# First three expert tiles from one-hot products, and two experts' weights split on GpSimd during attention

## What was changed

Three tiles, the first of experts 0, 1 and 2, no longer come through device memory. GpSimd splits each normalized row into a high and a low part (`pair_rows`), VectorE makes a 0/1 matrix per group that says which token stands in which of the 3 x 128 slots (`find_early`), and TensorE multiplies the two, group by group, into three PSUM banks (`dispatch`), from which VectorE and ScalarE copy the operands (`take_dispatched`). The rows are still scattered, and the tiles still loaded, for the shares and the row numbers. `w1` of experts 0 and 1 is split by GpSimd during attention into memory of its own; that memory also holds `w2` of these two experts, where `w2` of four was loaded early before. The order of the last groups' routing on TensorE, VectorE and ScalarE is another, with fewer filler matmuls (`hold_clock`), and the table of the extra tiles is made in the second tile.

```diff
-AHEAD = 4
+AHEAD = 2
+EARLY = 3
+RECORD = 2 * DF + FCH * D
...
-REPEATS = ((0, 1, 2), (3, 4, 5), (6, 7))
+REPEATS = ((0, 1), (2,), (3,), (4, 5), (6, 7))
...
+        biases.close()
+        rowpair = pool(ctx)("rowpair", [GTOK, GROUPS, 2 * D], F32R)
+
+        ahead = ExitStack()
+        pool(ahead)("ahead", [128, AHEAD, RECORD])
...
+        weights = sb("weights", [128, E, RECORD])
+        w1hi = weights[:, :, 0:2 * DF].bitcast(F32R).rearrange("p e (i f) -> p e i f", i=2)
+        w2s = weights[:, :, 2 * DF:RECORD].rearrange("p e (k c) -> p e k c", k=FCH)
...
+                if e < AHEAD:
+                    sp.wait_ge(gp_w1_high, e + 1)
+                else:
+                    sp.wait_ge(ac_w1_high, e - AHEAD + 1)
                 batch = [e in b for b in REPEATS].index(True)
...
+            attention_over(sp)
+            load_w2(AHEAD)
...
 
-            for j in range(3):
+            for j in range(2):
                 load_tile(j)
-            for e in REPEATS[1]:
-                repeat_high(e)
-            for j in range(3, NS):
+            repeat_high(2)
+            for j in range(2, 4):
                 load_tile(j)
-            for e in range(AHEAD, E):
+            load_w2(AHEAD + 1)
+            repeat_high(3)
+            for j in range(4, NS):
+                load_tile(j)
+            for e in range(AHEAD + 2, E):
                 load_w2(e)
...
+            def dispatch(g):
+
+                n = group(g)[1]
+                pe.wait_ge(gp_pair, 2 * (g + 1))
+                pe.wait_ge(dv_onehot, g + 1)
+                pe.wait_ge(ac_heads, GROUPS)
+                pe.wait_ge(dv_windows, 2 * GROUPS)
+                pe.wait_ge(ac_keys_turned, GROUPS)
+                for bank, pair in ((3, rowpair[0:n, g, 0:HEAD]), (6, rowpair[0:n, g, HEAD:2 * HEAD]), (7, rowpair[0:n, g, 2 * HEAD:3 * HEAD])):
+                    last = pe.matmul(ps[bank][:, 0:EARLY * SLOTS], pair, onehot[0:n, g, :], start=(g == 0), stop=(g == GROUPS - 1),
+                                     skip_group_check=True)
+                last.then_inc(pe_dispatched, 1)
...
-            hold_clock(ps[3], 6)
+            dispatch(0)
+            pe.wait_ge(dv_h2, GROUPS - 1)
+            project_out(GROUPS - 1)
+            dispatch(1)
+            x2_turn(GROUPS - 2)
+            places(GROUPS - 3)
+            logits(GROUPS - 2)
+            dispatch(2)
+            turn_combine(range(4))
+            places(GROUPS - 2)
+            output_biases(range(4))
+            x2_turn(GROUPS - 1)
+            dispatch(3)
+            logits(GROUPS - 1)
+            hold_clock(ps[2], 2)
+            dispatch(4)
             places(GROUPS - 1)
             pe.wait_ge(dv_both, 2 * GROUPS)
-            pe.matmul(ps[0][0:1, 0:E], ones[0:GTOK, 0:1], run[:, GROUPS, :], start=True, stop=True).then_inc(pe_counts, 1)
-            output_biases(range(4))
+            pe.matmul(ps[0][0:1, 500:500 + E], ones[0:GTOK, 0:1], run[:, GROUPS, :], start=True, stop=True).then_inc(pe_counts, 1)
+            hold_clock(ps[2], 2)
+            dispatch(5)
             turn_combine(range(4, GROUPS))
-            hold_clock(ps[3], 3)
-            output_biases(range(4, GROUPS))
-            hold_clock(ps[3], 6)
-
-
 
             def turn_tokens(j):
 
                 pe.wait_ge(xs_in[j % NS], 16 * (j // NS + 1))
-                if j >= 2:
...
-                pe.wait_ge(ac_x_high, j + 1)
-                pe.wait_ge(dv_x_low, j + 1)
+                if j < EARLY:
+                    pe.wait_ge(ac_dispatched, min(j, 1) + 1)
+                    pe.wait_ge(dv_dispatched, min(j, 1) + 1)
+                else:
+                    pe.wait_ge(ac_x_high, j - EARLY + 1)
+                    pe.wait_ge(dv_x_low, j - EARLY + 1)
+                b = j % EARLY
                 for c in range(2):
                     if j >= 1:
...
+                if j == 0:
+                    output_biases(range(4, GROUPS))
+                    pe.wait_ge(dv_first, 4)
+                    pe.wait_ge(dv_places, GROUPS)
+                if 1 <= j <= E:
...
+            def find_early(g):
+
+                n = group(g)[1]
+                for e in range(EARLY):
+                    ins = ve.tensor_scalar(onehot[0:n, g, e * SLOTS:(e + 1) * SLOTS],
+                                           const("place")[0:n, e * SLOTS:(e + 1) * SLOTS],
+                                           slot[0:n, g, e:e + 1], both[0:n, g, e:e + 1], ALU.is_equal, ALU.mult)
+                ins.then_inc(dv_onehot, 1)
...
+            find_early(DIRECT - 1)
+            residual(GROUPS - 1)
+            take_places(GROUPS - 3)
+            shares(GROUPS - 3)
+            send_kept(GROUPS - 3)
+            combine(GROUPS - 3)
+            route_direct(GROUPS - 2)
+            find_early(GROUPS - 3)
+            attention_over(ve)
+
...
+            take_places(GROUPS - 2)
+            for g in range(4):
+                add_bias(g)
             route_direct(GROUPS - 1)
+            find_early(GROUPS - 2)
+            take_places(GROUPS - 1)
+            find_early(GROUPS - 1)
+            shares(GROUPS - 2)
+            send_kept(GROUPS - 2)
...
+            def take_dispatched(tiles):
+
+                count = (tiles.stop - tiles.start) * SLOTS
+                cols = slice(tiles.start * SLOTS, tiles.stop * SLOTS)
+                ve.wait_ge(pe_dispatched, GROUPS)
+                ve.tensor_copy(xhi[:, tiles, 0, :], ps[3][:, cols].rearrange("p (j t) -> p j t", t=SLOTS))
+                ve.tensor_copy(xlo[:, tiles, :], ps[7][:, cols].rearrange("p (j t) -> p j t", t=SLOTS)).then_inc(dv_dispatched, 1)
+
+            take_dispatched(slice(0, 1))
+            take_dispatched(slice(1, EARLY))
             shares(GROUPS - 1)
-            send_direct(GROUPS - 1)
+            send_kept(GROUPS - 1)
             combine(GROUPS - 1)
-            attention_over(ve)
-
...
+                if j == 0:
+                    weights_low(2)
+                    weights_low(3)
+                elif j + 3 < E:
+                    weights_low(j + 3)
+                if j == 1:
+                    make_table()
...
+            attention_over(ac)
+            root(GROUPS - 1, 1)
+            combine_out(0)
+            x2_out(GROUPS - 1)
+            weight(GROUPS - 2)
+            weight(GROUPS - 1)
+            ac.wait_ge(w1_in, 16 * E)
+
+            def take_dispatched(tiles):
+
+                cols = slice(tiles.start * SLOTS, tiles.stop * SLOTS)
+                ac.wait_ge(pe_dispatched, GROUPS)
+                ac.activation(xhi[:, tiles, 1, :], ps[6][:, cols].rearrange("p (j t) -> p j t", t=SLOTS), ACT.Copy)
+                ac.activation(xend[0:TAIL, tiles, :], ps[6][0:TAIL, cols].rearrange("p (j t) -> p j t", t=SLOTS),
+                              ACT.Copy).then_inc(ac_dispatched, 1)
+
+            take_dispatched(slice(0, 1))
+            take_dispatched(slice(1, EARLY))
+            weights_high(2)
 
...
+            def pair_rows(g):
+
+                n = group(g)[1]
+                if g == 0:
+                    po.wait_ge(bias_out, 32)
+                link(po.tensor_copy(rowpair[0:n, g, 0:D], row[0:n, g, 0, 0:D]), gp_pair)
+                po.tensor_tensor(rowpair[0:n, g, D:2 * HEAD], row[0:n, g, 0, HEAD:D], rowpair[0:n, g, HEAD:D].bitcast(F32), ALU.subtract)
+                link(po.tensor_tensor(rowpair[0:n, g, 2 * HEAD:2 * D], row[0:n, g, 0, 0:HEAD], rowpair[0:n, g, 0:HEAD].bitcast(F32),
+                                      ALU.subtract), gp_pair)
+
+            def split_weights(e):
+
+                po.wait_ge(w1_in, 16 * E)
+                po.tensor_copy(w1hi[:, e, 0], w1s[:, e, 0])
+                link(po.tensor_copy(w1hi[0:TAIL, e, 1], w1s[0:TAIL, e, 1]), gp_w1_high)
+                po.tensor_tensor(w1lo[:, e, 0], w1s[:, e, 0], w1hi[:, e, 0].bitcast(F32), ALU.subtract)
+                link(po.tensor_tensor(w1lo[0:TAIL, e, 1], w1s[0:TAIL, e, 1], w1hi[0:TAIL, e, 1].bitcast(F32), ALU.subtract), gp_w1_low)
 
             def scatter(g):
...
+                if 3 <= g < 3 + AHEAD:
+                    split_weights(g - 3)
+            pair_rows(0)
+            pair_rows(1)
             po.wait_ge(sent_blank, 16)
             copy_row(2)
             scatter(0)
+            pair_rows(2)
             copy_row(3)
+            pair_rows(3)
             scatter(1)
             copy_row(4)
+            pair_rows(4)
             scatter(2)
+            copy_row(5)
+            pair_rows(5)
             scatter(3)
-            copy_row(5)
             scatter(4)
             scatter(5)
             po.wait_ge(sums_in, 16 * (GROUPS + 1))

```

More of the change, by code:

```diff
@@ L152, in constants @@
     put("tile", np.broadcast_to(np.arange(EXTRA)[:, None], (EXTRA, E)))
+    places = np.arange(EARLY)[:, None] * REGION * SLOTS + np.arange(SLOTS)[None, :]
+    put("place", np.broadcast_to(places.reshape(1, -1), (GTOK, EARLY * SLOTS)))
     return c
@@ L206, in build @@
         w1s = sb("w1s", [128, E, 2, DF])
+        biases = ExitStack()
```

(118 more changed lines are left out.)

162 lines of the change are left out of this document (58 added, 104 removed).

## What the kernel has to compute

```python
h = h + attention(layernorm(h))
m = layernorm(h)                          # 608 tokens x 192
topv, topi = top_k(softmax(m @ Wg), 2)
cw = topv / topv.sum(-1)
h = h + sum_k cw[:, k] * (relu(m @ W1[topi_k] + b1[topi_k]) @ W2[topi_k] + b2[topi_k])
```

## Where the time went without the edit

| | |
|---|---|
| timed runs, us | 246.63, 253.2, 268.22 (median 253.2) |
| profiled execution's own time, its span | 240.96 us, 238.8 us |
| busy over the span | PE 89%, DVE 50%, ACT 38%, POOL 30% |
| mean granted clock of TensorE | 0.881 |
| granted clock, 130 to 140, 140 to 150, 150 to 160, 160 to 220 us | 0.84, 0.50, 0.94, 1.00 |
| POOL busy in 50 to 110 us | 15.83 us |

### One profiled run, no edit

The page is one execution under the profiler, slowest core; times in us unless marked ns, Lnnn a source line. Parts: engine busy times, 40 slices in busy tenths (PEclk is TensorE's granted clock), DMA queues, the critical chain, the costliest instruction groups (busy, mean ns, idle before and its releaser), DMA issues.

```text
span 238.8 us, 5261 instructions
## 1 busy us (share of the span) xinstructions
PE 212.5 (89%) x1838; PEld 182.9 (77%) x1838; DVE 118.9 (50%) x331; ACT 90.4 (38%) x255; POOL 71.8 (30%) x92
## 2 busy tenths in 40 slices
PE   7979898969999988989969948999999999999930
PEld 7969697646777567767858827899999999999930
DVE  2344258592757581442574594665784343343200
ACT  2354945351244342112135751554332432442300
POOL 5007080460042232032074610003424325243240
PEclk9999999985999995555985955899999999999995
DMA  6999999999970000001023248951332423422214
GB/s 128 163 238 197 213 244 237 296 327 309 280 236 11 3 4 0 3 0 41 3 56 100 75 107 214 335 163 21 60 59 43 72 42 60 60 39 27 25 16 95
DMA packets 24005, 27.46 MB, mean 115 GB/s; under 512 B 2650, under 2 KB 20877, under 8 KB 23965
## 3 DMA queue, kind: packets, MB, share of 16 engines
q1 hardware_dynamic: 19885, 23.53, 39.0%
q0 software_dynamic: 3760, 2.95, 8.8%
q10 hardware_dynamic: 336, 0.66, 1.6%
HBM read 16.58 MB, written 9.42 MB: 109 GB/s over the span
## 4 chain that ended last, share of the span: by engine, by line
PE 74%; ACT 8%; DMA 6%; DVE 5%; issue 3%; SPq 1%; POOL 1%; DVEq 0%; ACTq 0%; POOLq 0%
PE ps L1040 13%; PE ps L1017 13%; PE ps L574 6%; PE ps L600 5%; DMA wemb<-in_L_tok_W_emb 4%; PE ps L705 4%; PE ps L1029 4%; PE ps L744 3%; PE ps L719 3%; PE ps L842 3%; PE ps L737 3%; PE ps L822 3%; ACT w1hi L1561 2%; ACT w1hi L1562 2%; PE ps L709 2%
## 5 line engine op out<-in xcount | busy, mean ns | idle before, releaser
L1753 POOL DMA_INDIRECT sums<-ys,xs x17 | 26.3, 1546 | 68.2 <-DMA sums<-ys,xs 33.0
L1040 PE MATMUL ps<-w2s,hidT 128*128 x204 | 36.1, 327 | 1.1 <-DVE hidT L1428 0.8
L1040 PEld LDWEIGHTS ps<-w2s,hidT 128*128 128x128 f32 x204 | 33.0, 189 | 2.2 <-issue 1.6
L574 PE MATMUL ps<-ones 128*128 128x128 f32 x190 | 30.8, 319 | 1.2 <-DVE ones L1090 1.2
L574 PEld LDWEIGHTS ps<-ones 128*128 128x128 f32 x190 | 27.9, 227 | 3.2 <-issue 1.8
L1017 PE MATMUL ps<-w1hi,xhi 128*128 x68 | 25.2, 371 | 1.5 <-DVE xhi L1408 1.5
L1640 ACT ACTIVATE ys<-ps,xs 128x192 f32<-128x192 f32 x17 | 7.2, 421 | 39.9 <-PE ps L1040 35.2
L1407 DVE TENSOR_TENSOR xlo<-ps,xhi 128x128 fp32r<-128x128 f32 x17 | 5.0, 292 | 30.2 <-ACT xend L1633 30.2
L1710 POOL DMA_INDIRECT sent<-row,index x12 | 13.5, 1122 | 17.4 <-DVE index L1284 10.2
L1211 DVE TENSOR_TENSOR at<-ps,bandw 114x684 f32<-114x684 f32 (+1 forms) x12 | 9.4, 787 | 12.6 <-PE ps L842 12.6
L1017 PEld LDWEIGHTS ps<-w1hi,xhi 128*128 128x128 f32 x68 | 13.3, 196 | 2.6 <-issue 2.6
(11 more groups left out here) (197 smaller groups left out, 417.3 us busy)
## 6 DMA issues: line engine op xcount, KB each, us to landing
sent<-blank SPq DMA_DIRECT2D x1, 5289.0 KB, 35.7
w2s<-in_L_ffn_W SPq DMA_DIRECT2D x8, 576.0 KB, 8.1
w1s<-in_L_ffn_W SPq DMA_DIRECT2D x4, 768.0 KB, 17.2
xs<-sent SPq DMA_DIRECT2D x17, 129.0 KB, 2.1
w1s<-in_L_ffn_W SPq DMA_DIRECT2D x4, 384.0 KB, 18.8
w1hi<-w1hi SPq DMA_DIRECT2D x8, 192.0 KB, 3.1
ximg<-in_x SPq DMA_DIRECT2D x12, 96.0 KB, 8.0
w1s<-in_L_ffn_b SPq DMA_DIRECT2D x1, 792.0 KB
```

The source lines that it names most:

```text
L574: pe.matmul(bank[:, 0:128], ones[:, 0:128], ones[:, 0:128], start=True, stop=True)
L1040: last = pe.matmul(ps[6 + j % 2][:, 0:D], hidT[:, k, :], of_expert(w2s[:, :, k, :], expert), start=(k == 0), stop=(k == FCH - 1))
L1753: po.indirect_dma_start(sums, bass.IndirectOffsetOnAxis(ap=xs[:, j % NS, WIDE + 1:].bitcast(U32), axis=0), ys[:, j % 2, :], None, compute_ ...
```

## Forecast, written ahead of the run

Bound by a chain of latencies before the first tile, then by TensorE from about 162 us. A start 9 to 10 us sooner, less 2 to 3 us, leaves about 7 us: 246 us, between 235 and 257.

## Measured

The edit cost 4.2% of the run time.

The changed kernel is slower: 255.28 us median (250.5 to 277.51, 10 runs) against 245.7 us (240.95 to 268.22, 10 runs) for the kernel before, a ratio of 1.0417 with a 95% interval of [1.0358, 1.0476]. The span of the profiled execution went from 238.8 to 250.8 us.

What follows compares the result with a forecast made beforehand.

Steps and rivals of the forecast that it cites:

- The first product starts near 138 us, 9 to 10 us sooner: Before the first tile: without scatter and load, its product starts near 137.5 to 138.5 us, some 9 to 10 us sooner.
- Two to three microseconds are lost between the first tiles: Between the first tiles: VectorE's low parts, some 4 us, then the table's 13 steps; 2 to 3 us taken off.
- Tile 3 still comes by scatter and load, inside the same 2 to 3 us: At tile 3: scatter and load remain, counted within the 2 to 3 us taken off the gain.
- From about 162 us on TensorE is the bound, at 4.6 us a tile, and the change leaves that alone: In the later tiles: TensorE bounds, 4.6 us from one tile's hidden product to the next, unchanged.
- GpSimd's splitting is hidden: On GpSimd: four added instructions per expert, about 11 us, hidden on an engine busy 16 of 60 us.
- The way to the other side: Routing tail, first tiles: half clock and delayed attention take the 7 us and 6 more; slower by over 2%: 0.16.

## Review

### Why the prediction was wrong

The forecast was 246 us, some 7 us faster than a median of 253.2 us; the kernel became 4.17% slower. The base was itself high, since more runs put the kernel before at 245.7 us; this changes neither the direction nor what follows.

**Main cause.** The one-hot products free only the first three tiles from the scatter. The fourth and later tiles, and every addition into `sums`, still hang on it, and the change made that path longer: the last group's rows can be loaded from 149.9 us on instead of 140.8, and the stores that the first addition waits for are issued at 162.9 us instead of 150.5, behind `w2` loads that now take 8.2 us of SyncE's queue instead of 4.3. Beside it stands a second path of about the same length, over the first product and the work that VectorE and ScalarE do in order between the tiles. They meet where ScalarE weighs the answers of the third tile: the first addition had landed at 175.0 us, TensorE's answers were done at 176.2 us. Behind this point stand ScalarE's splits of the `w1` of experts 6 and 7, the copies that need them, and the loads of tiles 6 and 7 behind the copies; in the kernel before, the last copy was issued by 159.4 us, ahead of all these loads. So tile 6's products start 62.4 us after the last group's attention output instead of 48.2, and behind it each tile again takes 4.6 us.

With the first product alone moved, 5.8 us sooner after the attention output, the kernel took 250.4 to 252.4 us, and ScalarE waited 5.9 us for the first addition. With the scatter alone moved, so that the rows were there 4 us sooner, it took 252.6 to 254.0 us, and ScalarE waited for TensorE. The changed kernel takes 250.5 to 252.7 us, and with both moved it took 245.7 to 248.1 us (ratio to the kernel before 1.0215). So neither path alone sets the end: that is shown. Two things limit it. With both moved the rows were there 6.9 us sooner, which is more than with the scatter alone. And each move alone did bring the weighing of the third tile 2 to 3 us forward, but tile 6's load then took 4.5 and 4.6 us to land instead of 2.4, and at tile 6's products nothing was left; why the load took longer is not shown.

Point by point:

- *The first product starts near 138 us, 9 to 10 us sooner.* This step failed. It counted the operations and not their places in the queues. TensorE turned the last rows at 134.3 us although they were ready at 129.1, because one group of one-hot products, a turning of combine weights, the places of the group before and 2.8 us of output biases stood ahead; VectorE wrote the operand's constant rows last, until 146.9 us. The product started at 148.2 us. The prices were about right (the last three one-hot products took 1.3 us against 1 us estimated), and with another order of this stretch the start was 141.5 us. The wait to be saved was also read in part wrongly: the load under way until 146.1 us is that of tiles 3 to 5. Tile 0's load was issued at 140.8 us, and loads of this kind took 2.1 us to land (the median), so its rows were there by about 143 us, an estimate; TensorE turned them behind filler matmuls that ran until 145.5 us, and these stood behind output biases that had waited for ScalarE's splits of `w1`.
- *Two to three microseconds are lost between the first tiles.* This step failed by more. From tile 0 to tile 6 the kernel before takes 29.1 us, the changed one 40.0, so 10.9 us. The forecast named VectorE's low parts and the table, and these do stand in the way: the third tile's ReLU waited for the table until 167.2 us. It left out that the additions start 10.3 us later, that five `w2` loads follow the scatter where four did, and that ScalarE's splits of experts 3 to 7 and the copies behind them moved in between the tiles. The Trainium skill, "TensorE: Matmul & The Clock Gate", table at the head, calls the queues of ScalarE and VectorE strictly first in, first out; the trace agrees, since the ReLU stood behind 13 instructions that it does not need.
- *Tile 3 still comes by scatter and load, inside the same 2 to 3 us.* This step failed most. The forecast named the scatter, but its sum has no term for a later one: the rows could be loaded 9.1 us later. VectorE had made the last row numbers at 144.6 us instead of 135.1; 5.4 us of that are the later places, and the rest is that the last one-hot matrix, the row numbers of the group before and the copies of the operands stood ahead of them.
- *From about 162 us on TensorE is the bound, at 4.6 us a tile, and the change leaves that alone.* This did not hold. In the changed kernel that pace begins with tile 6 at 188.2 us; from tile 3 to tile 6 it takes 18.7 us, the kernel before 14.2.
- *GpSimd's splitting is hidden.* Right: 5.3 us for one expert, 10.5 us for two against 11 estimated, and attention's last output came 2.5 us sooner than before.
- *The way to the other side (half clock, a longer VectorE queue, GpSimd delaying attention, 259 us).* In part right. VectorE's queue was part of it. The clock was 0.50 from 130 to 150 us where it had been 0.84 and 0.50, and again at 170 us after an idle stretch: tile 3's ten products took 3.4 us, at full clock they take 1.8. But eight filler matmuls put back ahead of the first product brought nothing (252.95 and 253.87 us), and the mean granted clock of these executions was no higher than the changed kernel's, so the price of the clock is not shown. GpSimd did not delay attention.

What stays open: with both paths shortened, the table made before the first tile and SyncE's queue in another order, the kernel took 244.8 to 245.0 us, still 1.0146 of the kernel before. In its chain stand the first two tiles' products at half clock (3.6 and 3.4 us) and ScalarE's splits ahead of the last copies; that these are the rest was read from one trace and not tried. Whether table and queue gained anything on top of the two paths is not clear either: the ratios, 1.0215 [1.0097, 1.0333] and 1.0146 [1.0083, 1.0208], overlap, and the two were not tried apart.

### What to carry to other kernels

A shortcut for the first pieces of a pipeline pays only if the pieces after them do not still need the long way: follow the first piece that keeps the old path, and price its start. When the sooner start is paid for with places in in-order queues, look at who stands behind those places, here the row numbers of the scatter. And when one fix moves its own milestone by 6 us and the end by nothing, look for a second path of the same length, at the instruction where both are waited for, and shorten both before judging either. A chain drawn by a profile names one releaser at each step: hold it against what the program waits for there.

### What the runs showed of the hardware that was not expected

An issue on SyncE is not always short: with transfers of 576 KB ahead, single issues of `w2` loads took 2.98 and 3.48 us in the changed kernel, where others took 0.47 us, and everything behind them in the queue waited. An indirect addition took 3.63 us in the changed kernel and 8.29 us with four such loads issued just ahead of it.
